# Normalized rows stored as two f16 parts and fetched by transposing DMAs

## The diff under test

In the layer stage `h2` gets a buffer of its own. ScalarE writes its f16 high part (times 1024) and VectorE the f16 low part into the second half of `both`, where `h2` lay in f32 before, so that a stored row still has 4 KB: 512 f32 of `x1`, 512 f16 high, 512 f16 low. In the expert stage SyncE fetches the two f16 parts by one transposing DMA straight into the form that the products take, and `x1` by a DMA of its own; the transposes of TensorE and the splitting by ScalarE and VectorE are gone.

```diff
+        h2 = pair("h2", [P, D])
+        parts = [v[:, 1, :].bitcast(F16) for v in both]
...
+                    pool.wait_ge(h_lo_ready, i - 3)
...
-                            t = pe.transpose(ps_h2[:, ch, :], both[(r - 2) % R][:, 1, ch * P:(ch + 1) * P], c.ident[:, :])
+                            t = pe.transpose(ps_h2[:, ch, :], h2[b][:, ch * P:(ch + 1) * P], c.ident[:, :])
...
+                        act.wait_ge(h2_ready, i - 1)
+                        act.activation(parts[(r - 2) % R][:, 0:D], h2[b][:, :], ACT.Copy, scale=1024.0).then_inc(h_hi_ready, 1)
...
-                        dve.tensor_scalar(both[r2][:, 1, :], both[r2][:, 0, :], mv[b][:, 0:1], rstd[b][:, :],
+                        dve.wait_ge(h2T_ready, past(i - 3))
+                        dve.wait_ge(h_lo_ready, past(i - 3))
+                        dve.wait_ge(out0_ready, past(i - 3))
+                        dve.tensor_scalar(h2[b][:, :], both[r2][:, 0, :], mv[b][:, 0:1], rstd[b][:, :],
                                           ALU.subtract, ALU.mult).then_inc(h2_ready, 1)
...
+                        dve.wait_ge(h_hi_ready, i - 2)
+                        dve.scalar_tensor_tensor(parts[r3][:, D:2 * D], h2[q][:, :], 1024.0, parts[r3][:, 0:D],
+                                                 ALU.mult, ALU.subtract).then_inc(h_lo_ready, 1)
...
-        both = [m.sb(f"both{b}", [P, 2 * D]) for b in range(U)]
-        hT_hi = [m.sb(f"hT_hi{b}", [P, D], F16) for b in range(3)]
-        hT_lo = [m.sb(f"hT_lo{b}", [P, D], F16) for b in range(3)]
+        x1 = [m.sb(f"x1_{b}", [P, D]) for b in range(U)]
+        hT = [m.sb(f"hT{b}", [P, 2 * CH, P], F16) for b in range(U)]
...
-        ps_t = [m.ps(f"ps_t{b}", [P, D]) for b in range(3)]
...
+            x1_v = slot_dram[:, 0:D].rearrange("(e p j) d -> e j p d", p=P, j=ST)
+            h_v = slot_dram.bitcast(F16)[:, 2 * D:4 * D].rearrange("(e p j) d -> e j p d", p=P, j=ST)
...
+                    sp.wait_ge(multiplied, past(n - 1))
+                    sp.dma_start_transpose(hT[r][:, :, :], h_v[bass.ds(t, 1), r, :, :].squeeze(0)).then_inc(h_loaded[r], 16)
                     sp.wait_ge(o_ready, past(n - 1))
-                    sp.dma_start(both[r][:, :], slot_v[bass.ds(t, 1), r, :, :].squeeze(0)).then_inc(loaded[r], 16)
+                    sp.dma_start(x1[r][:, :], x1_v[bass.ds(t, 1), r, :, :].squeeze(0)).then_inc(x1_loaded[r], 16)
...
-                if ok(n + 2):
-                    r, t, b = (q + 2) % U, e + (q + 2) // U, (j + 2) % 3
-                    pe.wait_ge(loaded[r], 16 * (t + 1))
-                    pe.wait_ge(t_low, past(n))
-                    for ch in range(CH):
-                        g = pe.transpose(ps_t[b][:, ch * P:(ch + 1) * P], both[r][:, D + ch * P:D + (ch + 1) * P], c.ident[:, :])
-                    g.then_inc(turned, 1)
...
-                    pe.wait_ge(t_low, n + 1)
+                    pe.wait_ge(h_loaded[q], 16 * (e + 1))
...
-                if ok(n + 2):
-                    d = (j + 2) % 3
-                    act.wait_ge(turned, n + 3)
-                    act.wait_ge(multiplied, past(n))
-                    act.activation(hT_hi[d][:, :], ps_t[d][:, :], ACT.Copy, scale=1024.0).then_inc(t_high, 1)
...
-                if ok(n + 2):
-                    d = (j + 2) % 3
-                    dve.wait_ge(t_high, n + 3)
-                    dve.scalar_tensor_tensor(hT_lo[d][:, :], ps_t[d][:, :], 1024.0, hT_hi[d][:, :], ALU.mult, ALU.subtract).then_inc(t_low, 1)
...
+                    dve.wait_ge(x1_loaded[r], 16 * (t + 1))
```

More of the change, by code:

```diff
@@ L1087, in layer_phase @@
                                "hi_ready", "lo_ready"))
+        h_hi_ready, h_lo_ready = m.sem("h_hi_ready"), m.sem("h_lo_ready")
         side_ready, sided_ready, f_used, top_ready = m.sem("side_ready"), m.sem("sided_ready"), m.sem("f_used"), m.sem("top_ready")
@@ L1438, in step @@
                         dve.wait_ge(out_stored[q], 16 * past(turn - 1))
-                        dve.scalar_tensor_tensor(out0[q][:, :], both[r3][:, 1, :], meta[r3][:, 0:1], both[r3][:, 0, :],
+                        dve.scalar_tensor_tensor(out0[q][:, :], h2[q][:, :], meta[r3][:, 0:1], both[r3][:, 0, :],
                                                  ALU.mult, ALU.add).then_inc(out0_ready, 1)
@@ L1497, in expert_phase @@
         w_loaded, bias_loaded = c.experts_loaded[0:2], c.experts_loaded[2]
-        loaded, stored = m.sem("loaded", U), swdge(c, U)
+        x1_loaded, h_loaded, stored = m.sem("x1_loaded", U), m.sem("h_loaded", U), swdge(c, U)
         top_ready, top_row, topT_ready, top_all, max_ready, bits_ready, recip_ready, scale_ready, w_high, w_ready = (
@@ L1502, in expert_phase @@
                                "scale_ready", "w_high", "w_ready"))
-        write_ready, turned, t_high, t_low, multiplied, y_ready, o_ready = (
-            m.sem(s) for s in ("write_ready", "turned", "t_high", "t_low", "multiplied", "y_ready", "o_ready"))
+        write_ready, multiplied, y_ready, o_ready = (
+            m.sem(s) for s in ("write_ready", "multiplied", "y_ready", "o_ready"))
         def turns(eng, slot):
@@ L1525, in _ @@
             w_v = expert_w.rearrange("e (c p) f -> p e c f", p=P)
-            slot_v = slot_dram.rearrange("(e p j) d -> e j p d", p=P, j=ST)
+            x1_v = slot_dram[:, 0:D].rearrange("(e p j) d -> e j p d", p=P, j=ST)
+            h_v = slot_dram.bitcast(F16)[:, 2 * D:4 * D].rearrange("(e p j) d -> e j p d", p=P, j=ST)
             def slot(n, j, k, e, q, ok):
@@ L1579, in slot @@
                         pe.wait_ge(w_ready, e + 1)
-                    pe.wait_ge(t_low, n + 1)
+                    pe.wait_ge(h_loaded[q], 16 * (e + 1))
                     pe.wait_ge(y_ready, past(n - 2))
                     for ch in range(CH):
-                        for part, (lhs, rhs) in enumerate(((hT_hi, w_hi), (hT_hi, w_lo), (hT_lo, w_hi))):
-                            g = pe.matmul(ps_y[j % 3][:, :], lhs[j % 3][:, ch * P:(ch + 1) * P], rhs[h][:, ch, :],
+                        for part, (low, rhs) in enumerate(((0, w_hi), (0, w_lo), (1, w_hi))):
+                            g = pe.matmul(ps_y[j % 3][:, :], hT[q][:, CH * low + ch, :], rhs[h][:, ch, :],
                                           start=ch == 0 and part == 0, stop=ch == CH - 1 and part == 2)
@@ L1663, in slot @@
                     dve.wait_ge(stored[r], 16 * t)
-                    dve.scalar_tensor_tensor(o[r][:, :], y[(j - 1) % 2][:, :], c.slot_prob[:, bass.ds(n - 1, 1)], both[r][:, 0:D],
+                    dve.wait_ge(x1_loaded[r], 16 * (t + 1))
+                    dve.scalar_tensor_tensor(o[r][:, :], y[(j - 1) % 2][:, :], c.slot_prob[:, bass.ds(n - 1, 1)], x1[r][:, :],
                                              ALU.mult, ALU.add).then_inc(o_ready, 1)
```

## The program it belongs to

```python
def _L0_ffn_ref(x, switch_w, switch_b, expert_w, expert_b):
    ...
    logits = xf @ switch_w.T + switch_b
    probs = jax.nn.softmax(logits, axis=-1)
    route_probs = jnp.max(probs, axis=-1)
    routes = jnp.argmax(probs, axis=-1)
    ...
    keep = pos < capacity
    buf = jnp.zeros((E, capacity, D), dtype=xf.dtype).at[routes, pos].set(xf)
    y = jnp.einsum('ecd,efd->ecf', buf, expert_w) + expert_b[:, None, :]
    gathered = y[routes, jnp.minimum(pos, capacity - 1)]
    out = jnp.where(keep[:, None], gathered, xf) * route_probs[:, None]
...
x = x + _L0_gnn_ref(_layernorm(x, axis=-1), ...)
x = x + _L0_ffn_ref(_layernorm(x, axis=-1)[None], ...)[0]
```

## Baseline

| | |
|---|---|
| median of 3 runs | 3019.33 us (3018.81 to 3020.32) |
| the profiled execution's own time | 3015.66 us |
| its span in the profile | 3013.9 us |
| TensorE (PE) busy | 2706.1 us, 90% |
| VectorE (DVE) busy | 2298.4 us, 76% |
| ScalarE (ACT) busy | 1470.5 us, 49% |
| mean granted TensorE clock | 0.926 |

### One profiled run, no edit

How to read it: one execution, slowest core, us unless ns; L and a number is a source line. 1 busy time by engine, 2 the same in 40 slices (tenths; PEclk the granted TensorE clock), 3 DMA queues, 4 the chain that set the end, 5 groups by cost and what they waited for, 6 DMA issues and landing times. The chain is left out here.

```text
span 3013.9 us, 46816 instructions
## 1 busy us (share of the span) xinstructions
PE 2706.1 (90%) x13298; PEld 1429.4 (47%) x13298; DVE 2298.4 (76%) x5037; ACT 1470.5 (49%) x2391; POOL 873.5 (29%) x1066
## 2 busy tenths in 40 slices
PE   8689656339999999999999999999999999949997
PEld 7666322114444444444444444444444444425553
DVE  7899678777777777777777777777777777558886
ACT  4325423166555555555555555555555555312221
POOL 5500188111222222222222222222222222124333
PEclk6579777669999999999999999999999999979999
DMA  5698488200111111111111111111111111068774
GB/s 185 219 363 329 183 274 297 106 25 22 53 53 53 52 52 52 52 52 52 52 52 48 47 48 46 44 42 41 41 40 40 40 38 38 26 218 274 261 258 151
DMA packets 125675, 325.65 MB, mean 108 GB/s; under 512 B 24523, under 2 KB 24945, under 8 KB 124208
## 3 DMA queue, kind: packets, MB, share of 16 engines
q1 hardware_dynamic: 89712, 233.93, 22.0%
q0 software_dynamic: 35904, 91.03, 9.0%
HBM read 183.36 MB, written 164.01 MB: 115 GB/s over the span
## 5 line engine op out<-in xcount | busy, mean ns | idle before, releaser
L1201 PE MATMUL l_ps_out<-w_hi,l_f_lo 128*128 128x512 f16 x2844 | 1078.6, 379 | 0.0
L1201 PE MATMUL l_ps_out<-w_hi,l_f_hi 128*128 128x512 f16 x2844 | 1078.5, 379 | 0.0
L1201 PE MATMUL l_ps_out<-w_lo,l_f_hi 128*128 128x512 f16 x2844 | 1078.5, 379 | 0.0
L1252 ACT ACTIVATE weights<-l_ps_agg,g_mid 128x512 f32<-128x512 f32 x316 | 200.7, 692 | 613.4 <-PE l_ps_agg L1193 613.4
L1201 PEld LDWEIGHTS l_ps_out<-w_hi,l_f_lo 128*128 128x128 f16 x2844 | 278.3, 98 | 336.2 <-issue 0.8
L1201 PEld LDWEIGHTS l_ps_out<-w_lo,l_f_hi 128*128 128x128 f16 x2844 | 278.3, 98 | 310.5 <-issue 0.8
L1201 PEld LDWEIGHTS l_ps_out<-w_hi,l_f_hi 128*128 128x128 f16 x2844 | 278.4, 98 | 308.7 <-issue 0.8
L1160 POOL TENSOR_SCALAR l_ve<-l_mv 128x1 f32<-128x1 f32 x79 | 35.0, 443 | 1146.4 <-DVE l_mv L1429 1146.4
L1278 ACT CAST l_f_hi<-weights 128x1024 f16<-128x1024 f32 x158 | 166.6, 1054 | 211.2 <-DVE weights L1331 211.2
L1407 DVE SCALAR_TENSOR_TENSOR l_f_lo<-weights,l_f_hi 128x512 f16<-128x512 f32 x79 | 54.7, 692 | 203.5 <-ACT l_f_hi L1305 203.5
L1266 ACT ACTIVATE l_side<-l_ps_agg,g_mid 128x512 f16<-128x512 f32 x316 | 202.1, 705 | 0.0
(11 more groups left out here) (297 smaller groups left out, 4637.5 us busy)
## 6 DMA issues: line engine op xcount, KB each, us to landing
slot_dram<-s_cleared SPq DMA_DIRECT2D x8, 6144.0 KB, 36.1
x_both<-slot_dram SPq DMA_DIRECT2D x96, 512.0 KB, 4.3
part_dram<-e_part SPq DMA_DIRECT2D x98, 256.0 KB, 4.9
n_x<-in_x SPq DMA_DIRECT2D x80, 256.0 KB, 3.1
weights<-in_x SPq DMA_DIRECT2D x79, 256.0 KB, 2.6
out<-weights SPq DMA_DIRECT2D x79, 256.0 KB, 2.0
g_expert_w<-in_expert_w SPq DMA_DIRECT2D x16, 1024.0 KB, 7.4
weights<-in_spline_w SPq DMA_DIRECT2D x8, 1024.0 KB, 25.3
```

The lines of the kernel that those rows point to most:

```text
L1201: mm = pe.matmul(ps_out[b][:, :], lhs[b][:, f, cols], rhs[:, ch, f, :], start=first and f == fs[0] and ch == 0 and part == 0, stop=last an ...
L1252: done = act.activation(y[g][:, j, :], flat(ps_agg[b]), ACT.Abs, bias=c.mid[:, 2 * g + j:2 * g + j + 1], scale=20.0)
```

## Measured

Run time went down by 0.99%.

The changed kernel takes 2991.37 us (median; 2986.59 to 2996.23), the kernel before 3019.82 us in the same comparison: a ratio of 0.9906 of the medians, 0.9901 with a 95% interval of 0.9890 to 0.9913. The profiled execution took 2990.51 us with a span of 2988.6 us.

The account below looks back on a forecast made before the run. TensorE bounded the expert stage at 3.25 us a slot; without the transposes the DMA would cap it at 2.85 us. Saving 0.40 us on 96 slots, 38 us, gave 2981 us, range 2958 to 3110.

Parts of the forecast that it names:

- the conversions added to the layer stage: Layer stage: 0.69 us of VectorE for each of 79 tiles, about as much ScalarE, fit into slack, put at zero.
- the fetch caps the gain: Expert stage: the DMA, not TensorE, limits the gain, leaving 0.40 us saved on each of 96 slots, 38 us.
- TensorE's need without the transposes: Expert stage: TensorE's busy time less 50.8 us of transposes, over 83 slots, gives 2.55 us a slot.
- the price of the transposing fetch: Expert stage: between 1.0 and 1.6 times a plain copy, which costs about 0.82 us for the normalized half.
- the DMA's limit: Expert stage: a DMA share of 0.78 was already 2.54 us busy a slot; 2.54 to 3.03 us needed after.
- the forecast 2.85: Expert stage: time in us taken for a slot after the change, set by the DMA with queueing.
- a ceiling of some 65 us: Expert stage: the most the change could gain, with TensorE at 2.55 us and VectorE at 2.20 plus waits a slot.
- break-even: Expert stage: transposing fetch near 1.9 times a plain copy; at three times, 4.18 us of DMA a slot, 3108 us.

## Afterwards

### Why the prediction came out right, and which of its steps did not hold

The prediction was 2981 us in a range of 2958 to 3110; the time was 2991.37 us, a gain of 28.5 us instead of 38. Direction and mechanism held: the transposes leave a TensorE that has no time to spare, the conversions added to the layer stage cost nothing, and the fetch caps the gain. Three sizes in the sum did not hold: TensorE's need without the transposes, the price of the transposing fetch, and the DMA's limit. That a slot of 128 rows came out at 2.90 us so near the forecast 2.85 is in part luck, since the fetch was priced too low and the DMA's need added up too high.

**The main cause.** The change takes the four f32 transposes of each slot off TensorE, which was busy for 262.11 of 270 us in the expert stage. With the transposes put back as work that nobody reads, the changed kernel took 3007.39 instead of 2991.37 us, and the stretch of the expert stage's products, which the change had cut from 309.1 to 278.5 us, was 300.1 us again: 21.6 of the 30.6 us. Over 84 slots in the middle of the stage, without its slow first products (up to 0.63 instead of 0.38 us each), it was 17.1 of 28.2 us. The removed VectorE split is a smaller part: put back alone it lengthened the stretch by 8.2 us, put back beside the transposes by 2.4 us (302.5 us). The other 6.6 us fit a chain from the transposes through ScalarE and VectorE, on which the products waited at changes of expert; that part is read from the trace of the kernel before and not isolated by a run.

**That the conversions added to the layer stage cost nothing held.** VectorE's busy time in 1640 us of that stage rose from 1241 to 1281 us and ScalarE's from 934 to 972, TensorE stayed busy throughout, and the stage's products took 1978.3 us instead of 1977.7.

**TensorE's need was put too low.** The prediction took the transposes' busy time, 50.8 us for 83 slots, 0.61 us each, out of TensorE's and got 2.55 us a slot and a ceiling of some 65 us. But the busy time of a group counts time that it shares with other groups: the three groups of products beside it come to 377.9 us in the same 270 us. In the chain of work that ended last in the kernel before, four transposes take 0.44 us, 0.59 us in one slot of six: (5 x 0.44 + 0.59) / 6 = 0.47 us. Then TensorE needs 262.11 / 83 - 0.47 = 2.69 us a slot, and the ceiling is 309.1 - 96 x 2.69 = 51 us. The forecast slot of 2.85 us did not rest on this term, as the DMA's was larger.

**The price of the transposing fetch was put too low, and the DMA's limit too.** The prediction allowed 1.0 to 1.6 times a plain copy, and put break-even at 1.9. With the fetch as a plain copy of the same bytes, the first queue (all that SyncE issues) was busy for 0.737 of 230 us in 82 slots, 2.07 us a slot; with the transposing fetch for 0.973 in 79 slots, 2.83 us. Of the 2.07 us the fetch's share by bytes (0.262 of 0.690 MB) is 0.79 us, so the transposing fetch takes about 0.79 + 0.76 = 1.55 us, 2.0 times a copy, an estimate from the queues' records. The single packets in the traces agree: the 256-byte packets of the transposing fetch took 1.54 us of the sixteen engines' time a fetch, 128 packets of 2 KB, as the plain one moves, 0.78 us. By the prediction's own sum, which added GpSimd's queue on top, 2.0 times would have made the kernel slower: 2.54 + 0.82 = 3.36 us a slot. It did not, because the queues overlap: together their packets show 1.13 of the time. The first queue alone, at 2.83 us a slot, is what lies near the measured 2.90.

The Trainium skill, Advanced Engine Details and Errata, section X-Bar Transpose (TRN2), puts transposing DMAs at about 90% of a copy's rate. The measurement differs: by the estimate above about half the rate here, for 128 rows of 2 KB that lie 24 KB apart in HBM.

**What holds the time where it is.** The transposing queue in the main, not SyncE's own time to issue and not the change of expert alone. With the plain copy in its place the products took 271.5 instead of 278.5 us and the kernel 2980.18 us, and SyncE waited for free buffers for 133.5 of 230 us; with the transposing fetch it waits 10.7 of 250, in the kernel before 225 of 270. With the next expert's weights made one slot earlier the kernel took 2988.61 us, no measurable difference: TensorE's wait for the weights (3.9 us in 230) vanished and its wait for the fetch grew from 9.6 to 13.2 us. SyncE can issue a slot's two fetches in 2.06 us, and with the x1 loads taken off it the kernel got slower, 3048.68 us; why it got slower is open. The cap is a soft one: TensorE's own need of 2.69 us lies close below, and with the plain copy the wait for the weights takes over (9.4 us in 230).

### What to carry to other kernels

A transpose on TensorE that feeds TensorE is worth trying as a DMA when TensorE is full and the issuing engine has been waiting for free buffers, as SyncE here for 225 of 270 us. Read its worth from the chain of waits, not from its group's busy time (0.47 against 0.61 us a slot here), and price a transposing fetch of this shape at about twice a copy until a trace says otherwise. After such a change look at what the issuing engine and TensorE wait for: here SyncE hardly waited for buffers any more and TensorE waited for the fetch, and making the weights earlier brought nothing more. A DMA share is no capacity: the queues' shares overlapped to 1.13 here, and the first queue showed 0.940 in a run in which TensorE never paused. A run with the plain copy in the fetch's place tells what the transposing costs.

### What the runs showed of the hardware

- A transposing fetch of 128 rows of 1024 f16 goes as 1,024 packets of 256 bytes (98,304 of them for the 96 fetches in the changed kernel's trace), a plain copy of it as packets of 2 KB. It holds SyncE for 1.23 us at the least, where the plain copy's issue took 0.33 us.
- Moving plain loads from the queue of the transposing fetches to ScalarE's own queue made the expert stage slower: 3.56 us a slot instead of 2.90, 247 GB/s instead of 291, with the same bytes to move. The Trainium skill, DMA: Bandwidth & Descriptors, section "Issuing engines are not separate DMA queues", says that DMAs of all issuing engines run on the same 16 DMA engines and interleave. The trace agrees that the second queue brings no rate: the transposing queue's records fill 0.691 of the time and the second queue's 0.306, and together they moved 46.82 MB in 230 us where the one queue moved 54.36. Why the two together move less than one queue is not settled; no run took it apart.
